# Four attentions: first weights loaded in the set-up phase, and rows of ones filled by two engines

### What does this kernel compute?

```python
for layer in (0, 1, 2, 3):
    xn = _layernorm(x, axis=-1)
    s = attention[layer](xn, ...)      # 16x64 rotary, 8x32 latent, 16x8, 16x64 heads
    g = _silu(ffn[layer](xn, ...))     # layer 1's gate is itself a small transformer
    x = x + s * g
```

### What was edited?

The loads of group 0 leave the item list and are issued, and waited for, at the end of `once`, before its barrier. In layer 2 these loads write parts of tiles that GpSimd clears, so SyncE first waits for the first side's clears. In layer 1 the rows of ones of `KB[1]` are written by GpSimd and no longer by VectorE.

```diff
     def sync(self, sp):
-        self.total, self.due = [0, 0], {}
+        self.total, self.due = [0, 0], {0: 0}
         for it in self.items:
-            if it[0] == "fetch":
+            if it[0] == "fetch" and it[1]:
                 g = it[1]
...
         self.once_more(dve, act, pool, sp)
+        first = self.core.sems("first_loaded")
+        load = Loads(sp.e, first)
+        self.load(load, 0, 0)
+        sp.wait_ge(first, load.n)
         self.core.end()
...
         dve.wait_ge(zeroed, 9)
-        for t in self.KB:
-            if t is self.KB[1]:
-                dve.wait_ge(by_pool, 8)
-            for r in self.row:
-                for b in range(4):
-                    dve.e.tensor_copy(t[r:r + 1, b * BANK:(b + 1) * BANK], one[r:r + 1, :])
+        pool.wait_ge(by_pool, 8)
+        for r in self.row:
+            for b in range(4):
+                s = slice(b * BANK, (b + 1) * BANK)
+                dve.e.tensor_copy(self.KB[0][r:r + 1, s], one[r:r + 1, :])
+                pool.e.tensor_copy(self.KB[1][r:r + 1, s], one[r:r + 1, :])
...
         sp.wait_ge(loaded, load.n)
+        sp.wait_ge(zeroed, 2)
         for d in range(2):
             for x in range(2):
                 pool.e.memset(self.w[d][x][:, :], 0.0)
```

### Where does the old version spend its time?

How to read it: one execution, slowest core, us unless ns; L and a number is a source line. 1 busy time by engine, 2 the same in 40 slices (tenths; PEclk the granted TensorE clock), 3 DMA queues, 4 the chain that set the end, 5 groups by cost and what they waited for, 6 DMA issues and landing times. The chain is left out here.

```text
span 5017.2 us, 68570 instructions
## 1 busy us (share of the span) xinstructions
PE 4451.9 (89%) x27252; PEld 2196.7 (44%) x27252; DVE 3169.0 (63%) x4190; ACT 2488.4 (50%) x3838; POOL 2285.9 (46%) x1307
## 2 busy tenths in 40 slices
PE   6999999997886788887789999996799999999998
PEld 3444444444564334333322222222455555555554
DVE  4756575736665777773278777865565666666565
ACT  2344444446664466562256666663344444444444
POOL 0455555567773487790100000000166666676674
PEclk8999999998998799898889999997899999999999
DMA  1000000002110000000000000000000000000000
GB/s 33 3 3 3 3 3 3 3 1 59 31 31 19 3 2 1 2 1 24 3 1 1 2 2 1 1 1 16 5 1 3 3 1 3 3 3 1 3 1 9
DMA packets 62001, 36.80 MB, mean 7 GB/s; under 512 B 36356, under 2 KB 53936, under 8 KB 61424
## 3 DMA queue, kind: packets, MB, share of 16 engines
q1 hardware_dynamic: 61680, 32.41, 2.5%
HBM read 22.03 MB, written 1.05 MB: 5 GB/s over the span
## 5 line engine op out<-in xcount | busy, mean ns | idle before, releaser
L799 DVE TENSOR_REDUCE L_part<-banks 128x2 f32<-128x1024 f32 (+2 forms) x1600 | 1880.4, 1188 | 938.7 <-PE banks L650 810.3
L784 ACT ACTIVATE L_weights<-banks 128x1024 f32<-128x1024 f32 (+1 forms) x1600 | 1556.4, 999 | 1063.7 <-PE banks L682 836.3
L708 PE MATMUL banks<-L_weights,L_V 128*32 128x512 f32 (+3 forms) x6400 | 1491.4, 603 | 2.8 <-ACT L_raw L733 1.8
L1035 POOL TENSOR_TENSOR L_wsum<-L_wsum,L_weights 128x1024 f32<-128x1024 f32 (+3 forms) x436 | 962.1, 2207 | 54.1 <-ACT L_weights L784 2.4
L1018 POOL TENSOR_TENSOR L_wsum<-L_wsum,L_two 128x1024 f32<-128x1024 f32 x238 | 568.0, 2386 | 823.3 <-DVE L_two L1000 820.5
L708 PEld LDWEIGHTS banks<-L_weights,L_V 128*64 128x64 f32 (+1 forms) x6400 | 282.7, 123 | 467.8 <-issue 406.0
L2433 POOL MEMSET A3m_ones<- 128x128 f32 x1 | 0.2, 204 | 1060.2 <-POOLq L97 1060.2
L650 PE MATMUL banks<-L_KH,L_QH 64*128 64x512 f32 (+3 forms) x1664 | 399.6, 437 | 45.4 <-DVE L_part L799 27.5
L682 PE MATMUL banks<-L_QH,L_KH 64*128 64x512 f32 (+3 forms) x1664 | 410.3, 428 | 18.1 <-issue 10.2
L682 PE MATMUL banks<-L_QL,L_KH 64*128 64x512 f32 (+3 forms) x1664 | 371.7, 382 | 0.0
L682 PE MATMUL banks<-L_QM,L_onesrow 64*128 64x512 f32 (+3 forms) x1664 | 371.6, 381 | 0.0
(11 more groups left out here) (438 smaller groups left out, 5873.3 us busy)
## 6 DMA issues: line engine op xcount, KB each, us to landing
F_early<-F_V SPq DMA_DIRECT2D x63, 128.0 KB, 2.3
F_tab<-xpos SPq DMA_DIRECT2D x8, 512.0 KB, 4.2
F_h<-L_ffn_h_w SPq DMA_DIRECT2D x2, 1024.0 KB, 8.2
F_wqkv<-L_ffn_wqkv SPq DMA_DIRECT2D x2, 768.0 KB
L_cos<-rope_cos SPq DMA_DIRECT2D x1, 1024.0 KB, 5.6
L_sin<-rope_sin SPq DMA_DIRECT2D x1, 1024.0 KB, 7.7
out<-X SPq DMA_DIRECT2D x4, 256.0 KB, 2.3
F_z<-F_x SPq DMA_DIRECT2D x32, 31.8 KB
```

The lines of the kernel that those rows point to most:

```text
L708: mm = pe.e.matmul(O[r, c:BANK], self.V[g % 2][:, kt, h, :], self.W[x % self.NW][:, y, c:BANK], start=kt < starts, stop=kt >= tiles - starts)
L784: act.e.activation(self.W[x % self.NW][:, :, c:BANK], self.banks(it)[:, :, c:BANK], ACT.Exp, scale=self.scale).then_inc(self.exped, 1)
L799: dve.e.tensor_reduce(self.part[n % 3][:, pr, j, p, :], self.banks(it)[:, :, 0:wide], AX.X, ALU.max).then_inc(self.mx_read, 1)
L1035: pool.e.tensor_tensor(acc[:, :, c:BANK], acc[:, :, c:BANK], W[:, :, c:BANK], ALU.add).then_inc(self.summed, 1)
```

### What were the times without the change?

| | |
|---|---|
| time, median of 3 runs | 5015.04 us (5014.09 to 5020.99) |
| the profiled execution | 5018.97 us |
| its span | 5017.2 us |
| TensorE busy | 4451.9 us, 89% of the span |
| VectorE, ScalarE, GpSimd busy | 3169.0, 2488.4, 2285.9 us |

### What happened to the run time?

New time over old: 0.9986, so close to no change.

| | before | changed |
|---|---|---|
| median, 20 runs each | 5014.07 us | 5007.31 us |
| lowest to highest | 5010.87 to 5020.99 | 5001.15 to 5018.23 |
| ratio, 95% interval | 1 | 0.9986 (0.998 to 0.9992) |

The change is faster by 6.8 us, 0.14% (by the interval 4 to 10 us); 5008.5 us was predicted. The profiled execution of the changed kernel took 5018.23 us (span 5016.4), the longest of its 20 runs, so its span can't stand for the kernel's time; the starts of the layers can be compared, each measured from its own first constant.

A forecast was written before the change was run, and what follows sets the result against it. The prediction took TensorE's idle time at each attention's start to be constants, barrier and loads in sequence. Its terms, -8.0 - 2.1 - 2.1 - 0.2 + 6 = -6.4 us, gave 5008.5 us, range 5001 to 5016.

The forecast's parts named there:

- Layer 1 saves 8 us, the path then being constants and barrier.: Layer 1's start: the 13 loads fit beside the constants, first product near 1628.1 instead of 1636.05, 8 us saved.
- Splitting the rows of ones brings nothing, as GpSimd needs 0.77 us a row.: Layer 1's constants: eight rows of ones on GpSimd, at the clears' 0.77 us each, end near 1627.6; no gain.
- VectorE would be done sooner: Layer 1's constants: VectorE would finish its rows of ones before GpSimd's eight, which end near 1627.6.
- Layers 0 and 3 save 2.1 us each.: Starts of layers 0 and 3: loads overlap constants, the barrier follows the later of the two; 2.1 us saved each.
- Layer 2's loads start only 0.5 us sooner, since SyncE waits for six others first, and the barrier takes that back: 0.2 us saved.: Layer 2's start: SyncE waits for six other loads until about 2473.05 before issuing the 13; 0.2 us saved.
- GpSimd's four operations move behind the barrier and hold VectorE up for about 6 us.: Layer 2's prologue: four 4.5 us operations begin near 2482.0, delaying VectorE's second key block about 6 us (0 to 8.3).
- three waits: Layer 2's new prologue: three VectorE waits for GpSimd's operations, like the one of 3.43 us against 0.75 us.
- The sum, -6.4 us.: Whole kernel: layers 1, 0, 3 and 2 and GpSimd's delay, -8.0 - 2.1 - 2.1 - 0.2 + 6 = -6.4 us.

### Why was the prediction right?

The main cause: in layer 1 the 13 loads of the first heads (8.6 us from first issue to first product) no longer stand behind 14 us of constants. With layer 1's early loads as the only change the kernel took 5005.36 us against 5013.75 us, 8.4 us saved, as much as the whole change brought (6.8 us). The gains of layers 0 and 3 (4.3 us by the traces; no run had them alone) are outweighed by a loss in layer 2 (7.1 us).

- *Layer 1 saves 8 us, the path then being constants and barrier.* Right: 23.22 us to the first product became 15.10 us, 8.1 us saved.
- *Splitting the rows of ones brings nothing, as GpSimd needs 0.77 us a row.* Right in the outcome: GpSimd's eight copies took 5.96 us. But "VectorE would be done sooner" was wrong: its eight took 5.99 us, beside GpSimd's, where sixteen took 6.07 us alone. The 0.77 us had been read from clears that ran beside eight of VectorE's (5.68 us), so it was a price with both engines copying; GpSimd's copies alone were not measured. With the ones on VectorE alone the first product came 0.43 us earlier.
- *Layers 0 and 3 save 2.1 us each.* Right: 2.2 and 2.1 us.
- *Layer 2's loads start only 0.5 us sooner, since SyncE waits for six others first, and the barrier takes that back: 0.2 us saved.* Right in kind, 0.1 us lost: the first load was issued 5.94 us after the first constant instead of 6.28, and from it to the bias matmul, now with the barrier, it was 9.00 us instead of 8.55.
- *GpSimd's four operations move behind the barrier and hold VectorE up for about 6 us.* Right in mechanism and size, 7.0 us in the traces (19.98 us from bias matmul to first maxima, 12.96 before). Its count was low: three waits were forecast, and VectorE waited once for each of the four operations, where it had waited for two before. The four also begin 0.7 us later than was read: 2474.36 us in the trace before, as 2473.67 was a short operation ahead of them. With layer 2's loads put back alone the stretch took 12.83 us and the kernel 4998.28 us; with layer 2's early loads as the only change it took 19.97 us and the kernel 5023.86 us, against 5013.75 us; with the four operations left out of the changed kernel 9.35 us and 4997.42 us. Leaving out the operations keeps the late barrier, so the loss is GpSimd's work beside VectorE's, not the barrier or the loads.
- *The sum, -6.4 us.* The medians moved by -6.8 us, the starts in the traces by -5.3 us. That the forecast came within 0.4 us of the medians is partly luck: the interval reaches from 4 to 10 us, and other parts of the traces differ by several us.

How the wait shows: VectorE's operation with two operands in SBUF took 3.41 us instead of 0.75, and ended 0.54 us after the GpSimd operation beside it, while operations with one operand in PSUM kept 0.16 us. The Trainium skill, "SBUF — State Buffer", section "Who interferes with whom", states this rule: a VectorE instruction with two inputs in SBUF contends with a GpSimd instruction that reads SBUF, and one with at most one such input does not, outside the modes that use both ports; what they contend for is an exclusive lock. The traces agree, with 9.91 us for two operations that take 1.5 us alone.

The one-row copies are the other form. Sixteen on one engine and eight on each of two engines both take about 6 us. One by one, a copy of VectorE alone took about 0.41 us; beside GpSimd's it took about 0.82 us, GpSimd's took about 0.80 us, and the two engines took turns: VectorE started copies at 1620.94 and 1621.69 us, GpSimd at 1620.69 and 1621.44. The same section of the Trainium skill's page "SBUF — State Buffer" names copies and casts among the operations that can take the shared ports, under conditions on their operands. The turns fit that.

### What carries over to other kernels?

A barrier that is moved later moves everything behind it, on every engine: list what the idle engines did there before. Here GpSimd's work for the layer's end, of which some 8 us had run in the shadow of the loads at no cost, came to stand beside VectorE's critical operations, and the same edit that saved 8 us in one layer lost 7 in another; made in the three other layers only it saved 15.5 us instead of 6.8.

Before splitting small copies between VectorE and GpSimd, look at the length of a copy on each while both run: when it doubles, as here from 0.41 to 0.82 us on VectorE, the split is worth nothing.

Read a wait for the other engine in durations far above the median of the same line, not in idle gaps.

### What did the runs show of the hardware?

- Eight 1x512 casts each on VectorE and GpSimd, side by side, took 5.99 and 5.96 us; sixteen on VectorE alone took 6.07 us. Side by side the two engines' copies started in turns, one on each about every 0.75 us.
- GpSimd's 128x2048 operations grew too where one began while a VectorE operation on two SBUF tiles was still ending: 4.83 us for the one that began at 2480.17, 0.46 us before the end of VectorE's Q operation, and 4.96 us for the next, which began at 2484.97, 0.58 us before the end of the first K operation (2480.56 + 4.99); 4.50 and 4.51 us for the two ahead of them.
- The barrier between the phases cost 0.4 us: 0.43 us from the last constant to the first product in layer 1, 0.40 us with the ones on VectorE alone.
